# Identity products on TensorE between the start of the kernel and the first attention tiles of a two-layer block

## The diff under test

`stay_warm(b, n)` issues n products of the identity with itself, 128 x 128 in f32, into PSUM bank b; nothing reads them. Its definition moves to the start of TensorE's program, and five calls are added: 45 products as soon as the identity is there, 8 after the transposes of group 0, 6 after the v product of group 0, 4 after the transposes of group 1, and 3 after the rest of the modulation. All go to bank 3, which holds no live data until the fourth score chunk.

```diff
@@ -1248,6 +1248,12 @@
             def mod_row(dst, n, j):
                 return mm(dst, silu_b[:, n, :], wmod[:, n, j * P:(j + 1) * P], start=True, stop=True)
 
+            def stay_warm(b, n):
+                for _ in range(n):
+                    mm(bank[b][:, 0:P], ident[:, :], ident[:, :], start=True, stop=True)
+
+            pe.wait_ge(ident_ready, 1)
+            stay_warm(3, 45)
             pe.wait_ge(silu_ready, 1)
             pe.wait_ge(ld_wmod[0], 16)
             mod_column(bank[1][:, 0:1], 0, 0)
@@ -1282,12 +1288,14 @@
                 last.then_inc(side_psum, 1)
 
             side_job(0)
+            stay_warm(3, 8)
             pe.wait_ge(w0T_ready, 1)
             pe.wait_ge(side_ready, 1)
             side_job(1)
             side_job(2)
             pe.wait_ge(mod_ready, 2)
             side_job(3)
+            stay_warm(3, 6)
 
             def mod_rest():
                 pe.wait_ge(ld_wmod[1], 16)
@@ -1349,7 +1357,9 @@
             score_chunks(0)
             score_chunks(1)
             side_job(4)
+            stay_warm(3, 4)
             mod_rest()
+            stay_warm(3, 3)
             for i in range(T):
                 n = nchunks(i)
                 for c in range(min(2, n)):
@@ -1395,10 +1405,6 @@
...
-            def stay_warm(b, n):
-                for _ in range(n):
-                    mm(bank[b][:, 0:P], ident[:, :], ident[:, :], start=True, stop=True)
...
```

## The program it belongs to

```python
x = L0_attn_x                                   # (1, 2048, 128)
mod = (_silu(L0_c) @ L0_wmod).reshape(1, 6, 1, -1)
sa, ca, ga, sb, cb, gb = (mod[:, i] for i in range(6))
ga = (2 * (ga >= 0) - 1) * jnp.maximum(jnp.abs(ga), 0.25)   # gb likewise
h = _layernorm(x) * (1 + ca) + sa
# attention 0: one head of 128, causal
Q, K, V = h @ Wq.T + bq, h @ Wk.T + bk, h @ Wv.T + bv
x = x + ga * (softmax(mask(Q @ K.T / sqrt(128))) @ V)
h = _layernorm(x) * (1 + cb) + sb
x = x + gb * ffn0(h)              # three cycles of a small coupling network
# layer 1: modulation from L1_c, L1_wmod in the same way, full attention
# with a piecewise multiplier on the scores, then a mixture of 8 experts
...
```

## Where the time went without the edit

| | |
|---|---|
| time, median of 3 runs | 369.79 us (368.63 to 369.92) |
| the profiled execution's own time | 367.07 us |
| its span | 364.8 us |
| TensorE products busy | 340.1 us, 93% of the span |
| VectorE busy | 282.3 us, 77% |
| ScalarE busy | 227.4 us, 62% |
| GpSimd busy | 63.5 us, 17% |
| chain that ended last | TensorE 84%, ScalarE 7%, VectorE 6%, DMA 1%, issue 1% |

### Profiler output for the unedited kernel

The page is one execution under the profiler, slowest core; times in us unless marked ns, Lnnn a source line. Parts: engine busy times, 40 slices in busy tenths (PEclk is TensorE's granted clock), DMA queues, the critical chain, the costliest instruction groups (busy, mean ns, idle before and its releaser), DMA issues.

```text
span 364.8 us, 5628 instructions
## 1 busy us (share of the span) xinstructions
PE 340.1 (93%) x1985; PEld 240.8 (66%) x1985; DVE 282.3 (77%) x628; ACT 227.4 (62%) x321; POOL 63.5 (17%) x105
## 2 busy tenths in 40 slices
PE   0899899999999789988989999999999999999996
PEld 0667586788777223473567777777777779876555
DVE  3758968768875456588999999899989998638763
ACT  1244344254341656666799888888888889556462
POOL 3380101001001000071122200422242223001000
PEclk9989999999999999999999999999999999999999
DMA  5600000011100152200000000000000000000102
GB/s 172 169 3 2 0 3 1 2 29 31 29 0 2 29 116 65 51 1 0 0 2 3 0 0 0 0 0 2 0 0 0 0 0 2 0 3 0 31 29 57
DMA packets 12020, 7.58 MB, mean 21 GB/s; under 512 B 4440, under 2 KB 10336, under 8 KB 12000
## 3 DMA queue, kind: packets, MB, share of 16 engines
q1 hardware_dynamic: 11280, 7.25, 7.8%
q10 hardware_dynamic: 720, 0.07, 0.1%
HBM read 3.12 MB, written 1.05 MB: 11 GB/s over the span
## 4 chain that ended last, share of the span: by engine, by line
PE 84%; ACT 7%; DVE 6%; DMA 1%; issue 1%; POOL 0%; ACTq 0%
PE b L1548 15%; PE sc L1528 13%; PE b L1333 8%; PE turn L1539 7%; PE sc L1308 7%; PE sc L1588 3%; PE sc L1374 3%; PE turn L1605 2%; PE b L1605 2%; PE turn L1320 2%; PE turn L1281 2%; PE b L1320 2%; PE turn L1381 2%; PE turn L1386 1%; PE b L1588 1%; ACT probs L707 1%
## 5 line engine op out<-in xcount | busy, mean ns | idle before, releaser
L1548 PE MATMUL b<-v,pT 128*128 128x128 f32 x512 | 62.5, 275 | 0.0
L1548 PEld LDWEIGHTS b<-v,pT 128*128 128x128 f32 x512 | 59.8, 192 | 0.6 <-issue 0.5
L1073 DVE TENSOR_SCALAR band<-scores 128x2048 uint8<-128x2048 f32 (+1 forms) x51 | 56.9, 1170 | 0.9 <-ACT scores L668 0.9
L1528 PE MATMUL sc<-ybuf,qbuf 128*128 128x512 f32 x120 | 54.0, 593 | 0.0
L668 ACT ACTIVATE scores<-sc 128x1024 f32<-128x1024 f32 x32 | 32.7, 1027 | 17.4 <-PE sc L1528 14.5
L1333 PE MATMUL b<-v,pT 128*128 128x128 f32 x272 | 36.3, 280 | 1.9 <-DVE pT L921 1.9
L718 ACT ACTIVATE pT<-turn 128x1024 f32<-128x1024 f32 x32 | 32.8, 1025 | 6.0 <-PE turn L1539 6.0
L1333 PEld LDWEIGHTS b<-v,pT 128*128 128x128 f32 x272 | 32.8, 192 | 5.5 <-DVE pT L921 3.1
L1528 PEld LDWEIGHTS sc<-ybuf,qbuf 128*128 128x128 f32 x120 | 21.8, 191 | 22.0 <-issue 22.0
L1539 PEld LDWEIGHTS turn<-ident,probs 128*128 128x128 f32 x256 | 29.4, 141 | 9.8 <-issue 7.9
L1539 PE MATMUL turn<-ident,probs 128*128 128x128 f32 x256 | 33.3, 273 | 1.4 <-ACT pT L718 1.2
(11 more groups left out here) (271 smaller groups left out, 580.0 us busy)
## 6 DMA issues: line engine op xcount, KB each, us to landing
qT<-ybuf SPq DMA_DIRECT2D x24, 128.0 KB, 2.3
xres<-in_L_attn_x SPq DMA_DIRECT2D x4, 256.0 KB, 7.8
out<-xres SPq DMA_DIRECT2D x4, 256.0 KB, 2.3
wmod<-in_L_wmod SPq DMA_DIRECT2D x2, 192.0 KB, 5.7
wmod<-in_L_wmod SPq DMA_DIRECT2D x1, 384.0 KB, 7.8
wfc_raw<-in_L_ffn_w_fc SPq DMA_DIRECT2D x4, 64.0 KB
wpr_raw<-in_L_ffn_w_proj SPq DMA_DIRECT2D x1, 256.0 KB
wqkv<-in_L_attn_W_qkv SPq DMA_DIRECT2D x1, 192.0 KB, 4.2
```

What stands on the lines that cost most here:

```text
L1073: last = nc.vector.tensor_scalar(steps8[:, k, a:b], scores[:, u, a:b], BAND_EDGES[k] / SCALE1, float(BAND_FLIPS[k]), ALU.is_ge, ALU.mult)
L1528: last = mm(bank[c], qbuf[:, u, :], kT[:, c * C:(c + 1) * C], start=True, stop=True)
L1548: last = mm(bank[6 + u][:, 0:P], pT[:, k // TPC, k % TPC, :], v[:, k, :], start=(k == 0), stop=(k == T - 1))
```

## On the chip

Change in run time: +1.1%.

The kernel became slower: 372.65 us (median of 20 executions, 369.36 to 374.74) against 369.88 us (20 executions, 365.57 to 372.11) measured beside it; ratio 1.0107, 95% interval 1.0077 to 1.0137. Every ratio here is the recorded one, taken over the fast executions alone and not by dividing the medians beside it (which gives 1.0075 here). The time lies above the predicted range. The profiled executions have spans of 372.5 and 364.8 us.

What follows compares the result with a forecast made beforehand. TensorE's half-rate start was taken to delay VectorE's normalisations: 1.1 us from their earlier start, 2.3 us with the modulation at full rate; weighed against 3.7 and 0.3 us, this gave 367.5 us, range 365.8 to 369.8.

Steps and rivals of the forecast that it cites:

- it should be at 2.4 GHz when its real work begins at 9.12 us.: TensorE's start: working from about 2 us brings full rate by 9.12 us, halving the 2.3 us of work to 11.41 us.
- the main sum: Start to first transpose of probabilities: VectorE's start 1.1 us earlier, rest of the modulation at full rate, 2.3 us gained.
- The adverse case: Start: 45 products at 218 ns throughout last 9.8 us, hold the first product 2.5 us; 372.3 us, chance of slower 0.07.
- About 1.1 us earlier: TensorE's first real work at doubled rate releases the weight transposes, and behind them VectorE, about 1.1 us earlier.
- The first transpose of probabilities at 21.1 us: After the modulation: this transpose moves from 23.45 to about 21.1 us if the rest of the modulation runs at full rate.
- A second fall of the clock in a pause of about 2 us before group 1 is normalised: TensorE, now ahead, pauses; seven products fill 0.8 us; if the clock falls there, about 0.3 us of gain is left.
- the feared price: Fourteen products after the pause cost 255 ns each instead of 116 if the clock falls in it.
- The gain of 2.3 us, were the burst short enough: Whole time: 2.3 us gained, the likeliest, weighed between 3.7 with the clock kept up and about 0.3 if it falls.

## Review

### Why the prediction was wrong

The main cause of the slower time is the length of the burst. 45 products of the identity took 12.92 us, from 1.83 to 14.75 us, while the silu that the first real product needs was there at about 9 us. TensorE is in order, so its first real product came at 14.6 instead of 9.12 us. Everything behind it was late: VectorE's normalisations by 4.35 us, the v products of the fifth attention tile (tile 4) by 4.91 us. With 22 products in place of 45 and nothing else changed, the burst ended at 9.3 us and the kernel took 367.23 us against 368.32 us before it, a ratio of 0.997 (0.9934 to 1.0006). With 45 and none of the later products it took 373.92 us (1.0161, interval 1.0105 to 1.0216), and with 22 and none of them 369.25 us (1.0033, interval 0.999 to 1.0077). So the burst's tail alone is enough for the loss.

Point by point:

- **"it should be at 2.4 GHz when its real work begins at 9.12 us."** This step failed: not the clock, which was up by about 7.3 us, but the start. That the burst would be over by 9.12 us was taken for granted, and its length stood at nothing in the main sum. The reason is a unit misread. A product of two f32 tiles is two passes in the trace, a transpose is one, and the prices at hand, 218 and 112 ns, were those of transposes. At 112 ns the burst's 90 passes need 10.1 us even at the full rate throughout, so it could not end before 11.9 us. The trace of the kernel before showed this: its first two one-column products stand there as four passes, and the rest of the modulation, seven one-column products in the program, as 14, which the description of the kernel before and the prediction both take for 14 products.
- **The adverse case**, a hold of 2.5 us by 45 products and 372.3 us, named the right wait, and came near the measured 372.65 us by luck. It charged 45 passes at half rate, 9.8 us, where there were 90, about 65 of them at full rate. The hold was 5.5 us, and a slower kernel got a chance of only 0.07.
- **"About 1.1 us earlier" for VectorE's start** through the doubled rate was right in size. In the kernel with 22 products VectorE's normalisations began at 16.35 instead of 17.34 us, 0.99 us earlier. In the changed kernel the same term is hidden in the sum: 5.47 us of delay at the first product are 4.35 us at the normalisations, 1.12 us given back.
- **The first transpose of probabilities at 21.1 us** was met within half a microsecond by the kernels with 22 products (21.58 and 21.27 us), and missed by 5.8 us in the changed one (26.92 us).
- **A second fall of the clock in a pause of about 2 us before group 1 is normalised**, of which seven products would fill 0.8 us: the seven stand behind that pause in the program, not in it, and are 14 passes. In the changed kernel the pause was 0.1 us, behind six products (12 passes) and the scores; the fourteen one-column passes ran at the full rate, 1.62 us, and the clock fell after them, to 0.50 from 28 to 30 us. Without the later products the pause was 1.0 us. With 45 the clock then fell within the fourteen passes, which took 2.48 us, so there the feared price came in part; with 22 they took 1.62 us and the clock read 0.50 from 22 to 26 us. With 22 and the later ones it read 1.00 throughout this stretch. Each is one profiled execution.
- **The gain of 2.3 us, were the burst short enough**, is not shown for the whole time. The fifth attention tile came 2.12 us earlier with 22 products and the later ones, but part of that is the fall of the clock at about 22 to 26 us in the profiled execution before, which not every execution of that kernel need have. Executions at a mean granted clock of 0.998 took 365.41 and 365.42 us before and 364.49 and 364.57 us with 22 products and the later ones: 0.9 us, near the 1.0 us of VectorE's earlier start.

The median loss of 2.8 us is smaller than the 4.91 us at the fifth attention tile. The executions of either kernel spread with the clock that they were granted: at a mean of 1.0 the kernel before took 365.4 to 365.5 us (2 of 23, measured with the experiments) and the changed one 369.4 to 369.8 us (6 of 20), about 4 us more; at 0.986 they took 369.5 to 370.0 and 373.4 to 374.7 us, 3.4 to 5.3 us more. With 45 and with 22 products, neither with the later ones, executions at 0.981 differ by 4.3 to 5.1 us. At like clocks the loss is near the delay, and the medians mix the levels. What places a fall in one execution and not in another was not tried.

### What to carry to other kernels

Price filler work in the trace's own unit before choosing its count: here one f32 product was two passes of 112 ns at full rate and 213 ns cold, so that 22 products (7.5 to 7.6 us) about filled the free 7.3 us and 45 held the engine for some 5 us more. On an in-order engine filler must end before the real work's inputs are there. A clock that is brought up early is worth only what the path behind it can use: here an earlier start of VectorE's normalisations, 1.0 us. The clock must also stay up: with 22 products alone it was lower over the whole execution (a mean of 0.970 to 0.991) than with the products in the later pauses (0.986 to 0.998), and the time 2 us longer.

### What the runs showed of the hardware

- A 128x128 product in f32 made two records, 45 products 90. The page FP8 and Floating Point Precision of the Trainium skill (TensorE Precision Notes) says that true FP32 takes four passes through the array. An estimate from that page's four passes, if each takes 128 cycles of 2.4 GHz, is 213 ns per product. The trace agrees within 5%: at the full rate records start 112 ns apart, which makes 223 ns per product; that a record holds two of the page's passes is an inference.
- The clock column reads 1.00 over the whole start, where passes 213 ns and later 112 ns apart show the two rates. The moment of the rise moved between executions: in the four kernels with a burst it came at about 7.3, 6.7, 6.4 and 7.0 us, the same 90 passes took 12.92 us in one trace and 12.45 us in another, and the same 44 took 7.49 and 7.62 us. TensorE: Matmul & The Clock Gate in the Trainium skill (Part 1, What you observe) says that the rise varies from run to run; these numbers agree.
- One kernel on one core spread by 1.3% with its granted clock: 365.4 us at a mean of 1.0, 370.0 us at 0.986 (the kernel before, measured with the experiments). In the profiled execution of the changed kernel the fall at 130 to 135 us, in the feed-forward part, came with 2.8 us of the span.
